# A transformer block on 8 cores: short tiles moved from the shared PSUM banks to the score banks

**Trace summary.** One profiled execution on the slowest core, in us unless ns is written; L12 is line 12 of the kernel. 1 busy time (PEld: TensorE's weight loads), 2 busy tenths in 40 slices (PEclk: granted clock), 3 DMA queues, 4 the chain that ended last, 5 costly groups with the idle time before them and its releaser, 6 DMA issues.

```text
span 2601.2 us, 43050 instructions; the slowest of 8 cores (2591.7 to 2601.2 us)
## 1 busy us (share of the span) xinstructions
PE 2376.1 (91%) x17336; PEld 1326.0 (51%) x17616; DVE 605.5 (23%) x1344; ACT 515.1 (20%) x864; POOL 138.8 (5%) x261
## 2 busy tenths in 40 slices
PE   0256999999999999879899999999999999999999
PEld 0234667776667766624344444444444444444444
DVE  3433343333333333313600101001010100000000
ACT  1421333333333333413400000000000000000000
POOL 0011000000000000100000000000000000000000
PEclk8567999999999999989899999999999999999999
DMA  9767434355333453694154344344434438554520
GB/s 235 180 113 144 74 74 74 73 98 97 77 74 72 85 99 64 102 203 138 53 97 81 68 78 81 73 90 81 80 68 80 81 72 155 122 118 103 119 73 33
DMA packets 62447, 252.57 MB, mean 97 GB/s; under 512 B 7984, under 2 KB 8496, under 8 KB 47920
## 3 DMA queue, kind: packets, MB, share of 16 engines
q0 software_dynamic: 37008, 184.76, 40.0%
q1 hardware_dynamic: 25248, 65.03, 8.3%
HBM read 405.15 MB, written 16.78 MB: 162 GB/s over the span
## 4 chain that ended last, share of the span: by engine, by line
PE 87%; DMA 7%; DVE 3%; issue 2%; ACT 1%; SPq 0%; DVEq 0%; POOL 0%; ACTq 0%; POOLq 0%
PE PS L843 33%; PE PS L859 17%; PE PS L560 12%; PE PS L574 9%; PE PS L821 3%; DMA ARENA<-xtok 3%; PE PS L741 3%; PE PS L770 2%; PE PS L733 2%; DMA ARENA<-wmod 2%; DMA ARENA<-xoT 2%; ACT ARENA L887 1%; PE PS L633 1%; PE PS L654 1%; PE PS L587 1%
## 5 line engine op out<-in xcount | busy, mean ns | idle before, releaser
L843 PE MATMUL PS<-ARENA 128*128 128x512 bf16 x4014 | 885.2, 381 | 13.1 <-ACT ARENA L953 8.8
L843 PEld LDWEIGHTS PS<-ARENA 128*128 128x128 bf16 x4096 | 401.8, 98 | 496.3 <-issue 16.4
L859 PE MATMUL PS<-ARENA 128*128 128x512 bf16 x2007 | 440.0, 379 | 2.2
L560 PE MATMUL PS<-ARENA 128*128 128x512 bf16 x1380 | 329.5, 379 | 6.6
L859 PEld LDWEIGHTS PS<-ARENA 128*128 128x128 bf16 x2048 | 200.4, 98 | 241.6
L937 ACT ACTIVATE ARENA<-PS 128x512 bf16<-128x512 f32 x352 | 209.8, 596 | 459.6 <-PE PS L741 258.5
L1248 DVE TENSOR_TENSOR ARENA<-ARENA,PS 128x512 bf16<-128x512 bf16 x128 | 88.0, 688 | 780.6 <-ACT ARENA L987 780.6
L574 PE MATMUL PS<-ARENA 128*128 128x128 bf16 x4096 | 256.5, 219 | 4.9 <-issue 4.6
L574 PEld LDWEIGHTS PS<-ARENA 128*128 128x128 bf16 x4096 | 235.6, 98 | 11.7 <-issue 7.9
L987 ACT ACTIVATE ARENA<-PS 128x512 bf16<-128x512 f32 x128 | 76.3, 597 | 789.3 <-PE PS L843 757.3
L560 PEld LDWEIGHTS PS<-ARENA 128*128 128x128 bf16 x1440 | 133.1, 98 | 140.4 <-issue 7.7
(11 more groups left out here) (106 smaller groups left out, 1280.5 us busy)
## 6 DMA issues: line engine op xcount, KB each, us to landing
ARENA<-wu POOLq DMA_DIRECT2D x64, 1024.0 KB, 7.8
ARENA<-wmod POOLq DMA_DIRECT2D x96, 512.0 KB, 11.6
ARENA<-wl POOLq DMA_DIRECT2D x32, 1024.0 KB, 9.0
ARENA<-wqkv POOLq DMA_DIRECT2D x48, 512.0 KB, 10.5
ARENA<-xtok SPq DMA_DIRECT2D x16, 1024.0 KB, 14.5
ARENA<-ARENA SPq DMA_DIRECT2D x96, 128.0 KB, 2.3
ARENA<-wo POOLq DMA_DIRECT2D x16, 512.0 KB, 27.4
ARENA<-xoT SPq DMA_DIRECT2D x32, 256.0 KB, 3.5
```

Of the source, the lines that this page charges most:

```text
L560: mm = e.matmul(bank(F_BANK[t]), wqkv_sb[:, n % 2, part, dc, :], hT[:, dc, i * 512:(i + 1) * 512], start=(dc == 0), stop=(dc == NDC - 1))
L843: mm = e.matmul(bank(2 * (k % 4) + proj), wu_sb[:, hc % 3, proj, dc, :], h2[:, hf, dc, :], start=(dc == 0), stop=(dc == NDC - 1))
L859: mm = e.matmul(bank((2 * dc + hf) % 8), wl_sb[u % 8][:, hl, :], act_at(part * 32 + hl)[:, hf * 512:(hf + 1) * 512], start=(part == 0 and ...
```

**Timings so far.**

- time, median of 3 runs: 2601.92 us (2601.32 to 2602.91)
- the profiled execution's own time: 2602.71 us
- its span, slowest of 8 cores: 2601.2 us (all: 2591.7 to 2601.2)
- TensorE busy: 2376.1 us, 91% of the span
- VectorE, ScalarE, GpSimd busy: 605.5, 515.1, 138.8 us
- chain that ended last: PE 87%, DMA 7%, DVE 3%, issue 2%, ACT 1%
- head stages, 320 to 1040 us: TensorE busy, granted clock: 57.7 to 58.7 of each 60 us, 1.00

**Reference program.**

```python
# x: (4, 2048, 2048); 16 heads of 128
mod = silu(c) @ wmod                       # six vectors: sa, ca, ga, sb, cb, gb
h = layernorm(x) * (1 + ca) + sa
q, k, v = h @ Wq, h @ Wk, h @ Wv           # per head; q and k get rope
g_cmp, g_slc, g_swa = split(sigmoid(h @ Wg), 3)
k_cmp, v_cmp = mean of k, v over blocks of 64 tokens        # 32 blocks
p_cmp = softmax(mask(q @ k_cmp.T * scale));  o_cmp = p_cmp @ v_cmp
sel = top 8 blocks of (p_cmp + 2 * own block)
o_slc = softmax(causal and selected(q @ k.T * scale)) @ v
o_swa = softmax(window of 64(q @ k.T * scale)) @ v
x = x + ga * (o_cmp * g_cmp + o_slc * g_slc + o_swa * g_swa) @ Wo
h = layernorm(x) * (1 + cb) + sb
x = x + gb * (gelu(h @ Wg0) * (h @ Wg1)) @ W_linear
```

**Patch.** Fillers are divided into long tiles (Q, K, V), which stay in banks 6 and 7 and are paced over the slots, and short tiles, each of which is issued whole at a fixed slot of the stage, behind the slot's scores and PV products. The score tiles and the short tiles take banks 4 and 5 in turn, in the order in which TensorE issues them; a score tile that follows a short one waits for that one's copy, or for the exponential of the score tile that held the bank. The slots: VC at 1, OT of the previous head's second half at 5, OT of this head's first half at 11, SC at 16, MG at 18, T at 20 and 21. ScalarE and VectorE copy the short tiles in those slots.

```diff
-def _stage_tiles(h):
-    n = h + 1
-    out = [("VC", h, 0)]
-    if n < H:
-        out += [("Q", n, 0), ("Q", n, 1)]
-    if h >= 1:
-        out.append(("OT", h - 1, 1))
...
+N_MM = {"Q": 16, "K": 16, "V": 64}
+COST = {"Q": 1.0, "K": 1.0, "V": 0.26}
+
+def _long_tiles(h):
+    n = h + 1
+    if n == H:
+        return []
+    return [("Q", n, 0), ("Q", n, 1), ("K", n, 0), ("K", n, 1), ("K", n, 2), ("K", n, 3),
+            ("V", n, 0), ("V", n, 1), ("V", n, 2), ("V", n, 3)]
+
+def _small_at(h):
+    n = h + 1
+    at = {1: [("VC", h, 0)], 11: [("OT", h, 0)], 18: [("MG", h, 0)]}
+    if h >= 1:
+        at[5] = [("OT", h - 1, 1)]
     if n < H:
+        at[16] = [("SC", n, 0)]
+        at[20] = [("T", n, 0)]
+        at[21] = [("T", n, 1)]
+    return at
...
+PE_ORDER = list(START_TILES)
 for _h in range(H):
-    F_TILES += _stage_tiles(_h)
...
+    for _p in range(NSL):
+        PE_ORDER.append(("S", _h, _p))
+        PE_ORDER += SMALL[_h].get(_p, [])
+        PE_ORDER += PACE[_h][1][_p]
+PE_ORDER.append(("OT", H - 1, 1))
...
+    elif _t[0] in ("Q", "K", "V"):
+        F_BANK[_t] = 6 + _kf % 2
+        _kf += 1
     else:
-        F_BANK[_t] = 6 + _k % 2
-        _k += 1
+        F_BANK[_t] = 4 + _ks % 2
+        _ks += 1
...
         def bank_free(t):
             b = F_BEFORE[t]
+            if b is not None and b[0] == "S":
+                e.wait_ge(p_rdy, b[1] * NSL + b[2] + 1)
...
-            if gs >= 2:
-                e.wait_ge(p_rdy, gs - 1)
-            sb = bank(4 + gs % 2)
+            bank_free(("S", h, p))
+            sb = bank(F_BANK[("S", h, p)])
...
         def fillers(h):
-            for t in _stage_tiles(h):
+            for t in _long_tiles(h):
...
                 for q in PV_AT.get(p, ()):
                     pv(h, q)
+                for t in SMALL[h].get(p, ()):
+                    for _ in TILE[t[0]](t):
+                        pass
                 for _ in range(PACE[h][0][p]):
                     next(stream)
...
-                for t in PACE[h][1][p]:
+                for t in SMALL[h].get(p, []) + PACE[h][1][p]:
                     if t[0] in ACT_KINDS:
                         drain(t)
```

More of the change, by code:

```diff
@@ L150, with _pace @@
 G_END = {g: p + 2 for p, g in LAST_OF_G.items()}
-N_MM = {"Q": 16, "K": 16, "V": 64, "VC": 16, "OT": 4, "SC": 9, "T": 4, "MG": 64}
-COST = {"Q": 1.0, "K": 1.0, "V": 0.3, "VC": 0.3, "OT": 0.3, "SC": 0.2, "T": 0.3, "MG": 0.14}
-def _stage_tiles(h):
+N_MM = {"Q": 16, "K": 16, "V": 64}
+COST = {"Q": 1.0, "K": 1.0, "V": 0.26}
+def _long_tiles(h):
     n = h + 1
-    out = [("VC", h, 0)]
-    if n < H:
-        out += [("Q", n, 0), ("Q", n, 1)]
-    if h >= 1:
-        out.append(("OT", h - 1, 1))
-    if n < H:
[L166 to L173, removed]
+    if n == H:
[7 more added lines that the diff above has]
+        at[5] = [("OT", h - 1, 1)]
+    if n < H:
+        at[16] = [("SC", n, 0)]
+        at[20] = [("T", n, 0)]
+        at[21] = [("T", n, 1)]
+    return at
+def _pace(h):
+    tiles = _long_tiles(h)
+    costs = [COST[t[0]] for t in tiles for _ in range(N_MM[t[0]])]
+    ends = [int(x) for x in np.cumsum([N_MM[t[0]] for t in tiles])]
+    total = sum(costs)
+    counts, done_at, i, acc = [], {}, 0, 0.0
+    for p in range(NSL):
+        n0 = i
+        while i < len(costs) and (acc < total * (p + 1) / NSL - 1e-6 or p == NSL - 1):
+            acc += costs[i]
+            i += 1
+        counts.append(i - n0)
+        done_at[p] = [t for t, en in zip(tiles, ends) if n0 < en <= i]
+    return counts, done_at
+PACE = [_pace(h) for h in range(H)]
+SMALL = [_small_at(h) for h in range(H)]
 START_TILES = [("Q", 0, 0), ("Q", 0, 1), ("K", 0, 0), ("K", 0, 1), ("K", 0, 2), ("K", 0, 3),
@@ L178 @@
                ("SC", 0, 0), ("T", 0, 0), ("T", 0, 1)]
-F_TILES = list(START_TILES)
+PE_ORDER = list(START_TILES)
 for _h in range(H):
-    F_TILES += _stage_tiles(_h)
-F_TILES.append(("OT", H - 1, 1))
+    for _p in range(NSL):
[3 more added lines that the diff above has]
+PE_ORDER.append(("OT", H - 1, 1))
+F_TILES = [t for t in PE_ORDER if t[0] != "S"]
 F_NO = {t: i for i, t in enumerate(F_TILES)}
@@ L191 @@
         DVE_NO[_t] = len(DVE_NO) + 1
-START_BANK = {("Q", 0, 0): 4, ("Q", 0, 1): 5, ("K", 0, 0): 0, ("K", 0, 1): 1,
-              ("K", 0, 2): 2, ("K", 0, 3): 3}
+START_BANK = {("K", 0, 0): 0, ("K", 0, 1): 1, ("K", 0, 2): 2, ("K", 0, 3): 3,
+              ("Q", 0, 0): 4, ("Q", 0, 1): 5}
 F_BANK, F_BEFORE = {}, {}
-_k = 0
-_held = {}
-for _t in F_TILES:
+_kf, _ks, _held = 0, 0, {}
+for _t in PE_ORDER:
     if _t in START_BANK:
         F_BANK[_t] = START_BANK[_t]
-    else:
-        F_BANK[_t] = 6 + _k % 2
-        _k += 1
+    elif _t[0] in ("Q", "K", "V"):
+        F_BANK[_t] = 6 + _kf % 2
+        _kf += 1
+    else:
+        F_BANK[_t] = 4 + _ks % 2
+        _ks += 1
     F_BEFORE[_t] = _held.get(F_BANK[_t])
     _held[F_BANK[_t]] = _t
[L207 to L233, removed]
 def _rope_pos(h):
@@ L936, in scalar_program @@
                     e.wait_ge(p_used, gs - 3)
-                e.activation(P_sb[:, gs % 4, :], bank(4 + gs % 2), AF.Exp, scale=KAPPA
+                e.activation(P_sb[:, gs % 4, :], bank(F_BANK[("S", h, p)]), AF.Exp, scale=KAPPA
                              ).then_inc(p_rdy, 1)
```

**Effect.** Faster: a run takes 0.85% less time than it did.

| | before | after |
|---|---|---|
| time | 2601.3 to 2605.0 us (4 executions) | 2579.4 to 2581.4 us (3 executions) |
| ratio, 95% interval | | 0.9915 (0.9896 to 0.9935) |
| span of the profiled execution, slowest core | 2601.2 us | 2579.9 us |
| TensorE busy | 2376.1 us | 2362.7 us |
| head stages, 320 to 1040 us: TensorE busy | 57.7 to 58.7 of each 60 us | 58.8 to 59.4 |

The kernel became 21 us faster (medians 2602.4 and 2581.4 us). Two more executions of the changed kernel, 2860 and 2932 us, had one die at a granted clock of 0.83 to 0.87 beside 0.96 to 0.98 on the other, and are left out, as such executions are in the experiments.

A forecast was written before the change was run, and what follows sets the result against it. TensorE was taken as the bound in the head stages. Five holes, 1.67 us a stage, make 25 us in 15 stages; with 2 us for new waits, 2601.9 - 25 + 2 = 2579 us, range 2571 to 2592.

The forecast's parts named there:

- five holes: Per head stage, TensorE waits behind short tiles: mod 0.24, V tile 0.33, compressed values 0.54, K tiles twice 0.28; 1.67 us together.
- busy 99% of a head stage: In the head stages TensorE was taken as the bound, busy 99%, with a stage lasting 55 us.
- 2 us for new small waits: Allowance on the whole kernel for new small waits, taken off the 25 us gain.
- the way to no gain: Compressed scores wait for K's block means, 1.5 us a stage, 23 us in all; time 2602 us; "same" given 0.09.
- 8.9 us from K's copy to the means: Old kernel's time from K's copy start to block means, against compressed scores coming about 7.5 us after the last K tile.
- the part after the heads: Last head stage and output projection hang on weight loads released by the last V tile, so would move earlier as a whole.
- banks whose copies have a whole tile's time: Q, K, V tiles alternate on such banks; with free score banks this takes all five holes away, 1.67 us a stage.
- score banks free by the next slot: Score banks, also holding short tiles, were to be free when the next slot starts, 2.3 us later.
- the holes at the output transposes: In each head stage a K tile starts 0.28 us late behind each of the two output transposes.
- the 0.54 us ahead of the compressed values: Compressed values start 0.54 us late each stage because the last V tile is only just being copied.

**Why the prediction was right, and where it was not.**

The main cause of the 21 us is that TensorE no longer waits between filler tiles: an undisturbed head stage (the shortest of the 14 full ones, from one head's first transposes to the next head's) fell from 54.96 to 53.31 us, 1.65 us, in 14 stages 23.1 us. The prediction had counted five holes of 0.24, 0.33, 0.54 and twice 0.28 us in the old trace, 1.67 us together. Counting a hole from start to start, with the matmuls' own time taken off, was the right way: the idle times that the timeline prints in brackets (0.17 and 0.38 us in the same places) would have given a third of it. That TensorE is busy 99% of a head stage was put too high: the table before shows 57.7 to 58.7 of 60 us, 96 to 98%. Nothing in the sum hangs on it.

The forecast of 2579 us met 2581.4 us. The term of the sum that was too small is "2 us for new small waits": about 5 us were measured. The prediction had named the right wait, the compressed scores for the block means of K, but only as the way to no gain. It happens in 5 or 6 of the 15 stages on every core, and its idle times come to 3.1 to 5.1 us a core. The 14 full stages hold 3.7 us beyond the undisturbed length, where the old kernel held 0.4, and the first stage takes 52.8 us. With the compressed scores one slot later, these 5 us are gone on the median core (0.0 us beyond, first stage 51.1 us). The reason is a margin of 0.14 us: where the swap of K's halves, a transfer ahead of the rope, is on time, the means are ready that long before they are wanted, and any late swap shows. The prediction's price for the wait, 8.9 us from K's copy to the means, was the old kernel's, in which the rope had been held up behind a V tile's copy; the chain by itself took 7.0 us.

That the sum still came within 2.4 us is in part luck. As means over the 8 cores the span fell by 20.6 us. The 14 full stages gave 20.4 of it, the first stage took 1.8 us more, and 2.0 us came from ahead of head 0's first transposes. That start took 4 us longer than here when only the compressed scores were moved, on another chip, so it is not put down to the change. The last V tile to the first up projection took 1.4 us more by the median core, so the part after the heads moved earlier nearly as a whole, as forecast.

The step that the runs corrected is the mechanism. The prediction said that banks whose copies have a whole tile's time, and score banks free by the next slot, take the holes away, as if the banks did it. Each half of the change alone makes the kernel no faster. With the new places but the old banks it was 13 us slower. The undisturbed stage was as long as before (55.04 us): the compressed scores and the mod tile then wait 0.73 and 0.92 us for a V tile's copy, which stands on VectorE behind the rope or behind the selection. The 13 us came on top of that, an estimated 9 us of them from falls of TensorE's clock, 5 or 6 a core at about 1.65 us. With the new banks but the old places the time did not change (ratio 1.0009, stage 54.80 us): a short tile then meets its bank a moment after a score tile or another short tile was put there, and waits for that exponential or copy. With the new places, and only the compressed scores and the mod tile in the score banks, the stage was 53.42 us and the time 0.9929 of before. So the places cure the holes at the output transposes, the compressed values and, but for 0.1 us, the transposes; the separate banks are needed for the two tiles whose neighbours VectorE copies late.

One of the five holes, the 0.54 us ahead of the compressed values, was no wait for a bank at all: these matmuls read the last V tile, and waited for its copy. With the new banks alone they still started 0.66 us late, and with the new places alone the wait was gone. The new pacing of the long tiles came with the new places in every run, so what it gives by itself is not shown.

**What to carry to other kernels.**

When tiles share two buffers, find for each tile what last held its buffer and where that copy stands in the copying engine's order, not only how long the copy takes. In this kernel, moving a short tile into the middle of a long one gave an on-time copy a slot to finish in; only a buffer of its own hid a copy that was queued behind other work. Before a consumer is moved earlier, take its producer's chain without the waits that the old order put into it, and leave more than the scatter of its slowest link, here a transfer that mostly landed 2.3 us after its issue began and sometimes up to 4.1 us.

**What the runs showed of the hardware.**

A short wait can be followed by a loss longer than itself. With the new places and the old banks, in one stage of core 3, TensorE was idle for 1.13 us up to 349.4 us and for 0.76 us up to 355.1 us. It then worked through the mod tile, 64 matmuls of one column, until 356.7 us, and at 357 us its granted clock fell. Busy time by window (PE, PEld, DVE, ACT, POOL, then the granted clock, DMA share and GB/s):

```profile
355.00:357.00 2.00, 1.92 (x70) 1.95 (x71) 0.08 (x1) 0.00 (x0) 0.00 (x0) 1.00 0.00 0
357.00:359.00 2.00, 2.00 (x23) 2.00 (x20) 0.08 (x1) 0.00 (x0) 1.64 (x4) 0.50 0.03 8
359.00:361.00 2.00, 2.00 (x21) 1.45 (x19) 0.00 (x0) 0.43 (x1) 0.47 (x1) 0.65 0.59 82
361.00:363.00 2.00, 2.00 (x32) 1.67 (x30) 0.69 (x1) 0.26 (x2) 0.00 (x0) 1.00 0.96 170
```

From 357 to about 360 us it ran at 0.50, the lower of its two levels (1.2 GHz), though it was busy all that time: 28 matmuls of 128 columns took 2.7 us, where the same 28 took 1.6 us in other slots. The Trainium skill's page "TensorE: Matmul & The Clock Gate" (Part 1) gives the same two levels. On that core six of the 14 stages had such a fall, and they were 1.6 to 2.4 us too long.

With the new banks and the old places the clock fell twice on each core in the 14 stages, each time within 2 us of the end of a mod tile and behind a single wait of 0.36 to 0.64 us just ahead of it. The kernel before waits 0.24 us ahead of its mod tile and in four more places, and its clock stayed at 1.00 in the head stages. Which part the wait has in a fall and which the mod tile, no run here shows. The changed kernel, in which nothing waits ahead of the mod tile, had a granted clock of 1.00 in every 60 us window from 320 to 1040 us.
